# Result rows of a mixture-of-experts layer: half of three chunks loaded before the expert stage ends, and the last stage kept in memory that the attention stage used

### What does this kernel compute?

```
x = x + layernorm(attention(layernorm(x)))        # 4 x 1024 tokens of 128
h = layernorm(x)
# each token chooses 8 of 64 experts; an expert takes its first CAP = 128 tokens
xe = zeros((E, CAP, H)).at[sorted_e, pos].set(tok_sorted, mode='drop')
ye = einsum(silu(xe @ w1) * (xe @ w3), w2)
out = segment_sum(ye[sorted_e, pos] * weight, token)   # eight rows a token, dropped ones zero
x = x + layernorm(out + shared_expert(h))
```

### What was edited?

The eight rows of a token are loaded in two halves: high (rows 4 to 7) and low (rows 0 to 3), so a piece has two DMAs, and its users wait for 32 instead of 16. The high halves of pieces 0 to 3 (chunks 0 to 2, since pieces 0 and 1 are halves of chunk 0) are issued by the sync queue in the expert stage, when the scatters of the last round but one have landed; no token has four chosen experts behind one of the last four experts, so the last round writes no high row. The low halves of pieces 0 to 2 are issued when the last round has landed, ahead of the end of the block. The other loads are issued in `finish` as before. The high rows lie in the q and k stacks of the attention stage, the low rows of chunks 0 to 3 in its `probs`, those of chunks 4 to 7 in new buffers, and `whole` in `const_xfT`; `finish` now runs while the stacks are held.

```
+LOW = TOPK // 2
+HIGH_EARLY, LOW_EARLY = 4, 3
 class ExpertRows:
+        q, k = stacks.q, stacks.k
+        self.high = [whole(a) for a in (q[0], q[1], q[2], q[3], k[0], k[2], k[3], k[1])]
+        self.low = [flat[:, c * PER * LOW * DIM:(c + 1) * PER * LOW * DIM] for c in range(CHUNKS // 2)]
+        self.results_in = [sem(f"results_in{c}") for c in range(len(PIECES))]
+    def place(self, parts, c):
+        first, tiles = PIECES[c].start % PER, PIECES[c].stop - PIECES[c].start
+        return parts[PIECES[c].start // PER].rearrange("p (t k d) -> p t k d", t=PER, k=LOW)[:, first:first + tiles]
+    def load_results(self, sp, results, c, half):
+        sp.dma_start(self.place((self.low, self.high)[half], c).rearrange("p t k d -> p t (k d)"),
+                     results.rearrange("(p t v k) d -> p t v (k d)", p=P, t=TILES, v=2)[:, PIECES[c], half, :]).then_inc(self.results_in[c], 16)
 run_experts, sync queue, after the last load of rows:
+            for r in range(ROUNDS - 1 - OUT_DEEP, ROUNDS - 1):
+                put_of(sp, r)
+            sp.wait_ge(up_ready, ROUNDS - 1)
+            for c in range(HIGH_EARLY):
+                rows_of.load_results(sp, results, c, 1)
+            put_of(sp, ROUNDS - 1)
+            sp.wait_ge(turned, ROUNDS)
+            sp.wait_ge(slot_read, 2 * ROUNDS)
+            for c in range(LOW_EARLY):
+                rows_of.load_results(sp, results, c, 0)
 finish, sync queue:
-            width = TOPK * DIM
-            for c in range(len(pieces)):
-                sp.dma_start(rows[c][:].rearrange("p t k d -> p (t k d)"),
-                             results.rearrange("(p r) d -> p (r d)", p=P)[:, tiles(c).start * width:tiles(c).stop * width]).then_inc(loaded[c], 16)
+            for c in range(LOW_EARLY, len(pieces)):
+                if c >= HIGH_EARLY:
+                    rows_of.load_results(sp, results, c, 1)
+                rows_of.load_results(sp, results, c, 0)
 finish, TensorE (VectorE alike, with low[c]):
-                pe.wait_ge(loaded[c], 16)
-                for r in range(ADDED, TOPK):
-                    mm = M(to, ident[:], rows[c][:, :, r, :], start=False, stop=(r == TOPK - 1))
+                pe.wait_ge(loaded[c], 32)
+                for r in range(LOW):
+                    mm = M(to, ident[:], high[c][:, :, r, :], start=False, stop=(r == LOW - 1))
```

More of the change, by code:

```diff
@@ L125 @@
 Q, DEEP, OUT_DEEP = 4, 7, 5
+PIECES = ([slice(0, PER // 2), slice(PER // 2, PER)] + [slice(c * PER, (c + 1) * PER) for c in range(1, CHUNKS - 1)]
+          + [slice(TILES - PER, TILES - PER // 2), slice(TILES - PER // 2, TILES)])
+LOW = TOPK // 2
+HIGH_EARLY, LOW_EARLY = 4, 3
+assert TOPK - LOW >= Q
 class ExpertRows:
@@ L1847, in _, with finish @@
                     turn(r + 3)
-def finish(nc, consts, results, out):
+def finish(nc, consts, rows_of, results, out):
     with ExitStack() as ctx:
@@ L1857, in finish @@
         x1, shared, ident = consts["x1"], consts["shared"], consts["ident"]
-        ADDED = TOPK // 2
-        HALF = PER // 2
-        pieces = [slice(0, HALF), slice(HALF, PER)] + [slice(c * PER, (c + 1) * PER) for c in range(1, CHUNKS - 1)] + [slice(TILES - PER, TILES - HALF), slice(TILES - HALF, TILES)]
+        pieces = PIECES
         size = lambda c: pieces[c].stop - pieces[c].start
         tiles = lambda c: pieces[c]
-        rows = [sb(f"choices{c}", [P, size(c), TOPK, DIM]) for c in range(len(pieces))]
-        whole = sb("whole", [P, TILES, DIM])
+        rows_of.low += [sb(f"low_rows{c}", [P, PER * LOW * DIM])[:] for c in range(CHUNKS // 2, CHUNKS)]
+        low, high = ([rows_of.place(parts, c) for c in range(len(pieces))] for parts in (rows_of.low, rows_of.high))
+        loaded = rows_of.results_in
+        whole = consts["xfT"][:].rearrange("p (t d) -> p t d", t=TILES)
         stats, mv = sb("statsE", [P, TILES, 6]), sb("mvE", [P, TILES, 2])
@@ L1869, in finish @@
         bank = [ctx.enter_context(nc.psum_tensor(f"sum_bank{a}", [P, CHUNK], F32)) for a in range(2)]
-        loaded = [sem(f"loadedE{c}") for c in range(len(pieces))]
         stored = sem("storedE")
@@ L1910, in sum_and_stats @@
             def sum_and_stats(c):
-                dve.wait_ge(loaded[c], 16)
-                V.tensor_tensor(rows[c][:, :, 0:2, :], rows[c][:, :, 0:2, :], rows[c][:, :, 2:4, :], ALU.add).then_inc(summed, 1)
+                dve.wait_ge(loaded[c], 32)
+                V.tensor_tensor(low[c][:, :, 0:2, :], low[c][:, :, 0:2, :], low[c][:, :, 2:4, :], ALU.add).then_inc(summed, 1)
                 dve.wait_ge(summed, sum_step(c, PAIRS))
-                V.tensor_tensor(whole[:, tiles(c), :], rows[c][:, :, 0, :], rows[c][:, :, 1, :], ALU.add).then_inc(summed, 1)
+                V.tensor_tensor(whole[:, tiles(c), :], low[c][:, :, 0, :], low[c][:, :, 1, :], ALU.add).then_inc(summed, 1)
                 dve.wait_ge(summed, sum_step(c, FOUR))
@@ L1993, in program @@
             run_experts(nc, table, consts, rows_of, results)
-        finish(nc, consts, results, out)
+            finish(nc, consts, rows_of, results, out)
 def shape_constants():
```

### What did one profiled run look like?

How to read it: one execution, slowest core, us unless ns; L and a number is a source line. 1 busy time by engine, 2 the same in 40 slices (tenths; PEclk the granted TensorE clock), 3 DMA queues, 4 the chain that set the end, 5 groups by cost and what they waited for, 6 DMA issues and landing times. The chain is left out here.

```text
span 1122.4 us, 16408 instructions
## 1 busy us (share of the span) xinstructions
PE 899.5 (80%) x5114; PEld 290.1 (26%) x5190; DVE 818.8 (73%) x1314; ACT 685.9 (61%) x1416; POOL 559.2 (50%) x729
## 2 busy tenths in 40 slices
PE   6648999999999999999999999999986541736076
PEld 3311222222222222222222222222212221535043
DVE  5788888889889889988988998898831531322057
ACT  5715777777787787777778777777874210323113
POOL 6780020224357455645735655563576754556535
PEclk9868999999999999999999999999998655666589
DMA  5893422012332222222223112000222003410097
GB/s 139 260 256 60 135 60 63 13 40 58 79 101 88 91 96 56 48 50 82 82 89 113 39 40 51 5 6 14 80 87 86 2 3 98 114 44 14 19 393 281
DMA packets 107181, 96.35 MB, mean 86 GB/s; under 512 B 51406, under 2 KB 86512, under 8 KB 105046
## 3 DMA queue, kind: packets, MB, share of 16 engines
q1 hardware_dynamic: 89846, 88.12, 26.0%
q0 software_dynamic: 14336, 4.25, 1.8%
q10 hardware_dynamic: 2912, 2.93, 1.2%
HBM read 49.36 MB, written 65.24 MB: 102 GB/s over the span
## 5 line engine op out<-in xcount | busy, mean ns | idle before, releaser
L269 DVE TENSOR_REDUCE half_max<-s_pair 128x2 f32<-128x1024 f32 x512 | 602.1, 1218 | 76.2 <-PE s_pair L258 69.5
L1423 ACT ACTIVATE probs<-st_bank 128x512 f32<-128x512 f32 x1024 | 544.1, 602 | 169.1 <-PE st_bank L1519 155.1
L1285 POOL DMA_INDIRECT table<-rows,keys_i x256 | 256.3, 1001 | 181.7 <-PE pv_bank L1528 67.2
L1519 PE MATMUL st_bank<-q_stack,k_stack 98*128 98x512 bf16 (+1 forms) x948 | 303.9, 387 | 19.7 <-ACT probs L1423 10.0
L1528 PE MATMUL pv_bank<-probs,values 128*9 128x512 f32 x2048 | 268.6, 596 | 8.0 <-issue 3.0
L258 PE MATMUL s_pair<-k_stack,q_stack 64*128 64x512 bf16 x1024 | 202.9, 395 | 30.1 <-DVE half_max L269 25.3
L258 PEld LDWEIGHTS s_pair<-k_stack,q_stack 64*128 64x128 bf16 x1024 | 49.2, 93 | 346.0 <-issue 199.9
L1519 PEld LDWEIGHTS st_bank<-q_stack,k_stack 98*128 98x128 bf16 (+1 forms) x1024 | 77.8, 97 | 171.6 <-issue 87.8
L1723 POOL DMA_INDIRECT results<-out,ids x64 | 62.3, 974 | 54.6 <-ACT out L1785 38.8
L1756 DVE TENSOR_TENSOR h<-s_pair,gsig 128x256 f32<-128x256 f32 x16 | 6.8, 425 | 70.2 <-ACT gsig L1777 47.4
L1174 POOL CAST shift<-minus_max 128x16 bf16<-128x16 f32 x32 | 6.5, 203 | 98.8 <-DVE minus_max L275 98.7
(11 more groups left out here) (253 smaller groups left out, 857.6 us busy)
## 6 DMA issues: line engine op xcount, KB each, us to landing
results<-zeros SPq DMA_DIRECT2D x8, 2048.0 KB
choices<-results SPq DMA_DIRECT2D x6, 2048.0 KB, 23.4
table<-blank SPq DMA_DIRECT2D x8, 772.0 KB, 6.8
probs<-table SPq DMA_DIRECT2D x16, 386.0 KB
q_stack<-q_image SPq DMA_DIRECT2D x96, 64.0 KB
k_stack<-k_image SPq DMA_DIRECT2D x96, 64.0 KB
k_image<-k_piece SPq DMA_DIRECT2D x16, 256.0 KB, 3.2
table<-rows,keys_i POOLq DMA_INDIRECT x256
```

What stands on the lines that cost most here:

```text
L269: nc.vector.tensor_reduce(halves[:, h:HG:SIDE_HEADS, tile, half], stacks.s_pair[slot % S_SLOTS][:].rearrange("p (s k) -> p s k", s=SIDES), ...
L1285: pool.indirect_dma_start(out=table, out_offset=bass.IndirectOffsetOnAxis(ap=keys_i[c % 2][:, pick:pick + 1], axis=0), in_=rows[c % 2][:, ...
L1423: A.activation(probs[:, s % P_SLOTS, :], st_bank[at % ST_BANKS][:], ACT.Exp).then_inc(bank_free, 1)
L1519: M(bank(at)[:], k_stack[g][own, tile // PER, h, tile % PER * P:(tile % PER + 1) * P], q_stack[g][own, half, h, :], start=True, stop=True) ...
```

### How fast was the old version?

| what | before |
|---|---|
| median of 3 runs | 1124.87 us |
| the profiled execution: its own time, its span | 1124.24 us, 1122.4 us |
| last scatter of the expert stage issued | from 1059.01 us, 0.97 us long |
| loads of `finish` issued | from 1067.05 us |
| chain of waits, DMA of `results` into `choices` | 3% of the span |
| DMA rate between 1072 and 1105 us | 427 GB/s |

### What happened to the run time?

About level: a run takes 0.49% less time than it did.

Over twenty executions the changed kernel took 1116.66 us in the median (1112.77 to 1121.46), the kernel before 1123.07 us (1116.31 to 1126.37). The ratio is 0.9951, with a 95% interval of 0.9937 to 0.9964: 0.49% or about 5.5 us faster; the two medians themselves lie 6.4 us apart. The profiled execution took 1117.99 us, its span is 1116.2 us.

What follows compares the result with a forecast made beforehand. DMA loads were taken as only just the bound of the last 60 us, ahead of TensorE. 1124.9 - 4.5 (earlier start) - 1.4 (faster chunks) + 0.4 (delays) = about 1119.4; predicted 1119.2 us, range 1115.8 to 1123.2.

Steps and rivals of the forecast that it cites:

- the earlier start: Last stage: the first piece starts 4.5 us earlier (1067.4 for 1071.93), with 0.4 us taken off for early loads' delays.
- the faster pace: Last stage: with data ahead, a chunk costs 4.66 us instead of 4.89, so six chunks give 1.4 us more.
- the loads bound the stage by little: Last stage: loads set 4.89 us a chunk, but TensorE is busy 9.52 us of 10 and VectorE 8.86.
- TensorE would set the pace next: Last stage: with data ahead, a chunk costs what TensorE needs, 4.89 x 0.952 = 4.66 us.
- the block would end at 1067 as before: End of the expert stage: the last round lands near 1063, and the rest until 1067 is the block's end.
- the early loads' effect on the scatters: End of the expert stage: early loads share engines with the last scatters and may delay them and the block's end; 0.4 us.
- the last round lands near 1063: End of the expert stage: read from scatter data last seen near 1061.2 and engines then empty until 1067.8.
- The conclusion drawn from it: Before 1067: the rest after the landing is the block's end; 3.1 MB of high rows fit the idle stretch.
- The high rows were expected by about 1066: Idle DMA stretch: 3.1 MB of high rows, after a landing near 1057, load at 0.4 MB a us until about 1066.
- TensorE would begin at its low clock as before: Start of the last stage: TensorE still begins at its low clock after its idle time; no size given.
- The strongest way to a slower kernel: Scatters land shortly before 1067, low rows queue until 1072, and 2 KB runs slow loads below TensorE's use: about 1127 us.
- The lower rate: Loads of the last stage: runs of 2 KB bring the rate below what TensorE uses; part of the 1127 us case.

### Why the time fell, and where the prediction was right and wrong

The main cause: the last stage was bound by the loads of 16.8 MB of result rows, and these now start ahead of the end of the expert stage's block and run without a gap, so that the stage is bound by TensorE and VectorE instead. Counted from the end of the last scatter's issue, the span ended after 57.0 us instead of 62.4. Of these 5.4 us, 1.9 lie in the earlier first addition (10.09 us for 11.95) and 3.5 in the work behind it, where the waits for loads are gone (46.9 us for 50.5). With none of the loads early, but the same memory and the same halves, the kernel took 1122.24 us where the kernel before took 1119.92 (ratio 1.0029): the gain is the head start, and nothing else in the change. Neither half alone gave all of it. With only the high rows early the span ended 60.5 us after the last scatter's issue, with only the low rows 60.3, with both 57.0. The ratios stand in the same order, 0.9983, 0.9972 and 0.9951 (0.9940 in a second comparison), but for the low rows alone the 95% interval (0.9949 to 0.9994) overlaps with that of the change.

The prediction said 1119.2 us, 5.7 us less than the 1124.87 us it started from (its sum gives 1119.4; the 0.2 us between them have no reason with them). The measured ratio makes 5.5 us, and the time of 1116.66 us lies inside the range. Its mechanism held, but that the size came out is luck: the earlier start was put 2.2 us too large (4.5 less 0.4 us, for 1.9), the faster pace 2.1 us too small (1.4 for 3.5), and these made up for each other:

- That the loads bound the stage by little, and that TensorE would set the pace next, was right in kind. The term was too small: it took 4.66 us a chunk from TensorE's busy share of 95% and so 1.4 us for six chunks. Busy shares read beside waits did not give what the work needs: without waits TensorE is through a chunk in 4.29 us (3.43 + 0.86 in the chain of waits), and VectorE, for which the same working (89% of 4.89) gives 4.33, needs 4.48 and sets the late pace. The gain behind the first addition was 3.5 us.
- That the first piece would start 4.5 us earlier was wrong; it was 1.9 us. The step that failed is that the block would end at 1067 as before, with 0.4 us for the early loads' effect on the scatters. The block ended 3.0 us later relative to the scatters (10.05 us for 7.07 from the end of the last one's issue). With 3 MB of high rows under way the last scatter landed 4.27 us after its issue, without them 1.49 us, and the block ends 5.6 to 5.8 us behind the landing in every trace that shows both.
- That the last round lands near 1063 in the kernel before was read from the silence of the DMA engines, some 1.5 us too late. With only the low rows early the landing came 1.49 us after the issue, which would be 1061.5 there. The conclusion drawn from it held: most of the wait until 1067 was the end of the block, and 5.2 MB could be issued ahead of it. The high rows were expected by about 1066 (3.1 MB from 1057 at the rate it names give 1064.8); the last of them landed 7.1 us after the last scatter's issue, 2.9 us before the block ended, so the first addition did not wait for them.
- That TensorE would begin at its low clock as before held: the granted clock was 0.50 (1.2 GHz) from 1069 to 1074 us after the change and 1.00 from 1075 on, behind 18.89 us without work; before it, 0.50 from 1067 to 1077 us, behind 17.84 us.
- The strongest way to a slower kernel was that a late landing and a lower rate come together. Both came (2.8 us, and 386 GB/s), and the gain stayed, as the low rows of the first half chunk were in when the block ended.
- The lower rate was named as a danger and is real: 386 GB/s with runs of 2 KB for 427 GB/s with runs of 16 KB. It makes a chunk 5.41 us where loads bind. The changed kernel doesn't pay it, as its loads never come last; with none of them early it was 3 us slower than the kernel before. The loads of half rows also leave out every other 2 KB of the tensor, and no run separates this from the length of the run.

The page "DMA: Bandwidth & Descriptors" of the Trainium skill (section "Specifications") gives 512 bytes as the least transfer for line rate. Here loads in runs of 2 KB were 10% slower than loads in runs of 16 KB (386 for 427 GB/s), so runs well above 512 bytes did not have the full rate in this kernel. The same page (section "Queues, rings and completion order") says, of transfers issued on the sync and scalar queues, that the write which counts up a transfer's semaphore lands only after every earlier write of its DMA engine, over all queues. Whether the scatters of GpSimd were held so, the trace shows only in part: the 64 KB of the last scatter themselves move 2.5 us later with 3 MB of loads on the same engines (from 3.0 us after the end of its issue instead of 0.5), which is most of the 2.8 us. Whether they wait for a share of the engines' time or behind the signals of the scatters ahead of them stays open.

Did the late landing cost anything? A version with 1 MB of high rows ahead of the landing and the rest right behind it started 2.6 us earlier and was no faster: 57.7 us from the last scatter's issue to the end of the span for 57.0, ratio 0.9959 for 0.9940, intervals overlapping. Its DMA engines had paused for 1.8 us around the landing, and the loads bound again at 5.4 us a chunk. So an earlier start of the work brought nothing here, as it then waited for loads. Whether another share before the landing, 2 MB say, would be faster than both was not run.

### What carries over to other kernels?

Where a stage is bound by loads of data that an earlier stage wrote, split the data by when it is final, and issue the early part before the block's end; check first what the next engines in line need for a unit without waits. The distance between the starts of their instructions, where they follow each other without a wait, gives it; the busy share beside waits was too high for TensorE here (4.66 us for 4.29) and too low for VectorE (4.33 for 4.48). A load under way beside the last scatters moves their landing and all that waits for it, but here nothing was to be won by avoiding it, as the loads then bound. Count the idle time of the DMA engines, not only the instant of the first work: the version that kept them busy and started late was as fast as the one that started early.

### What did the runs show of the hardware?

- The end of a block with indirect DMAs from GpSimd took 5.58 to 5.78 us from the landing of the last one to the first instruction of the next block, in five traces, with 2 to 6 MB of loads issued ahead of it. The landing is the smaller part: with only low rows early, 1.49 us for the landing and 5.58 us for the block make 7.07 us, and 7.07 us is what looks like one wait in the kernel before. What the engines do in the 5.58 us no trace shows.
- Scatters of 64 KB landed 1.49 us after the end of their issue with no load under way, 1.67 and 1.68 us with 1 MB of loads issued before them, 4.27 and 4.40 us with 3 MB. The data of the last one moved from 0.5 us after that instant with no load, from 3.0 us with 3 MB.
- Loads from HBM, on one core, ran at 427 GB/s in runs of 16 KB and at 386 GB/s in runs of 2 KB that leave out every other 2 KB.
- With 2 KB runs the sync queue was held at each issue once several megabytes were outstanding: 2.58 us for a load of 1 MB, about the time in which 1 MB is moved, against 5.02 us for all ten loads of the kernel before.
